# Turning k and x2 of each attention chunk by DMA on SyncE's queue, with ternary stores on GpSimd's queue

## The chip, the cores and the metric

The kernel runs on the 8 cores of one Trainium2 chip. Each core takes one sequence of 4096 tokens of 1024 features; nothing passes between cores. The time is that of the slowest core, in device microseconds. The engines of a core are TensorE (PE in the profile, PEld for its weight loads), VectorE (DVE), ScalarE (ACT), GpSimd (POOL) and SyncE (SP). Each runs its own program in order and waits on semaphores. DMAs are issued here from SyncE (SPq, the hardware queue) and from GpSimd (POOLq, the software queue).

## The reference

```
def attn(x):                      # per token t, per head of 64, 16 heads
    q, k, v = x @ W_q, x @ W_k, x @ W_v
    G += k (k . C)                # C, G, S are 64 x 64 states
    S += k k^T
    C += q v^T
    o = q . (S C - G)
    return o @ W_o
def ffn(x):                       # rows rounded to 8 bits, weights to -1, 0, 1 times a mean
    h = silu(bitlinear(x, w_gate)) * bitlinear(x, w_up)     # 1024 -> 4096
    return bitlinear(h, w_down)
x = layernorm(x + attn(x))
x = layernorm(x + ffn(x))
```

The scale of a ternary weight matrix is the mean of its absolute values, so all of a matrix is read once for the mean and once more for rounding.

## The kernel before

The sequence is cut into 32 chunks of 128 tokens (index c or i). The program has two parts. The first runs the attention over the chunks and, beside it, reads the three feed-forward matrices in 96 units of 128x1024, first for the sums (7 units a chunk, chunks 0 to 13), then for quantising (16 units in 3 chunks, chunks 14 to 31). The last 32 units belong to the down projection: their ternary values (`p0w8`, two buffers, 128 KB each) are stored in HBM (`w8_hbm`) from chunk 26 on. The second part is the feed-forward over the chunks; it turns its hidden rows by DMA on SyncE's queue already (`hqT`, line 303).

TensorE's order in the first part is written out by hand (its loop runs i from -2). In round i: the product U of chunk i (`scores("U", ...)`, left operand `x2T`), Q of chunk i+2 (`proj_T`, line 415), B of chunk i+1 (left operand `kT`), K of chunk i+2, O of chunk i (`o_T`), X2 of chunk i+1 (`x2`, reads `kc`), V of chunk i+1, the two state products (of `x2s` and `vc` into `pD`, of `kc` with itself into `pS`), and the output product of chunk i (`wo`, line 529). Between the state products and `wo` TensorE turns x2 of chunk i+1 (`x2_T`, line 448) and k of chunk i+2 (`k_T`, line 439), each with 8 transposes of 128x128 into a PSUM bank. Six banks `pb` are handed out in rotation (`bank_table`); a product takes its bank when whoever reads the bank's last content is done.

ScalarE copies the products out of PSUM: Q, K, O, X2 (into `x2s`), V, the two states, and the two turned chunks (`copy_T`: into `x2T`, and after its later weight units of the round into `kc`). Its `pump` does the weight units that fall to it, the first of a round before the copies of K, the others before the copy into `kc`.

VectorE in round i adds the output product to x of chunk i-1 (`residual1`, which frees the banks of `wo`), masks U of chunk i, takes the statistics, masks B of chunk i+1, normalises chunk i-1 (semaphore `v_nm`), and does its weight units.

SyncE in round i:

```
e.wait_ge(v_nm, i)
eng.dma_start(out=s1_hbm[(i - 1) * C:i * C, :], in_=x_c[(i - 1) % 3][:])
x_load(i + 2)     # waits until the store of this x_c buffer has landed
w8_stores(i)      # each waits for its unit
```

GpSimd loads the weight units into four buffers `p0in` (each load waits until the unit four before it is done), loads the transposed x (`xT`) for two chunks at a time, and computes the reciprocal root of the variance.

Of the kernel before, what the change touches and what calls it, by code (L numbers as in the profile page):

```python
# [9 lines left out]
BF16 = mybir.dt.bfloat16  # L10
# [5 lines left out]
D = 1024  # L16
# [7 lines left out]
NC = 32  # L24
# [43 lines left out]
def bank_table():  # L68

    banks = {}  # L70

    def use(kind, c, n):
        if 0 <= c < NC:
            for k in range(n):
                banks[kind, c, k] = len(banks) % 6

    for i in range(-2, NC):
        use("U", i, 4)
        if i == 14:
            use("sum", 0, 1)  # L80
        for c in q_chunks(i):
            use("Q", c, 2)
        use("B", i + 1, 4)
        use("K", i + 2, 2)
        use("O", i, 2)
        use("X", i + 1, 2)
        use("V", i + 1, 2)
        use("xT", i + 1, 1)
        use("kt", i + 2, 1)
        use("W", i, 2)  # L90
    return banks


def build_program():
# [21 lines left out]
    with ExitStack() as st:  # L116
        E = st.enter_context

        def sem(name):
            return E(nc.semaphore(name))  # L120

        def sems(name, n):
            return [sem(f"{name}{i}") for i in range(n)]
# [7 lines left out]
        d_s1l = sems("d_s1l", 4)  # L131
        d_wd = sems("d_wd", 4)
        d_y = sems("d_y", 2)
        d_hT = sems("d_hT", 4)

        t_Q, t_K, t_V, t_kt = sem("t_Q"), sem("t_K"), sem("t_V"), sem("t_kt")
        t_B, t_U, t_X, t_O = sem("t_B"), sem("t_U"), sem("t_X"), sem("t_O")
        t_XT, t_S, t_D, t_W, t_sum = sem("t_XT"), sem("t_S"), sem("t_D"), sem("t_W"), sem("t_sum")
        t_g, t_u, t_xT, t_d = sem("t_g"), sem("t_u"), sem("t_xT"), sem("t_d")

        v_init, v_B, v_U = sem("v_init"), sem("v_B"), sem("v_U")
# [3 lines left out]
        v_xs, v_xq, v_xT = sem("v_xs"), sem("v_xq"), sem("v_xT")  # L145
        v_dn, v_bn2, v_ag2, v_y = sem("v_dn"), sem("v_bn2"), sem("v_ag2"), sem("v_y")

        s_Q, s_K, s_V, s_kt = sem("s_Q"), sem("s_K"), sem("s_V"), sem("s_kt")
        s_X, s_O, s_XT = sem("s_X"), sem("s_O"), sem("s_XT")
        s_S, s_D = sem("s_S"), sem("s_D")  # L150
        s_rs, s_p1, s_w8 = sem("s_rs"), sem("s_p1"), sem("s_w8")
        s_sil, s_q1, s_xq1 = sem("s_sil"), sem("s_q1"), sem("s_xq1")
# [90 lines left out]
        def sync(eng):  # L243
            e = Lane(eng)
            eng.dma_start(out=trium[:], in_=trium_d).then_inc(d_trium, 16)
            eng.dma_start(out=ident[:], in_=ident_d).then_inc(d_ident, 16)

            def x_load(c):
                e.wait_ge(d_s1[c % 3], 16 * (c // 3))
                eng.dma_start(out=x_c[c % 3][:], in_=x_d[c * C:(c + 1) * C, :]  # L250
                              ).then_inc(d_x[c % 3], 16)

            def w8_stores(i):
                for u in quants_at(i):
                    if u >= 64:
                        ws, wn = unit_done(96 + u)
                        e.wait_ge(ws, wn)
                        eng.dma_start(out=w8_hbm[:, (u - 64) * D:(u - 63) * D],
                                      in_=p0w8[u % 2][:]).then_inc(d_w8[u % 2], 16)

            e.wait_ge(d_wv[1], 16)
            x_load(0)
            x_load(1)
            for i in range(NC):
                if i >= 1:
                    e.wait_ge(v_nm, i)
                    eng.dma_start(out=s1_hbm[(i - 1) * C:i * C, :], in_=x_c[(i - 1) % 3][:]
                                  ).then_inc(d_s1[(i - 1) % 3], 16)
                if i + 2 < NC:
                    x_load(i + 2)  # L270
                w8_stores(i)
            e.wait_ge(v_nm, NC)
            eng.dma_start(out=s1_hbm[(NC - 1) * C:NC * C, :], in_=x_c[(NC - 1) % 3][:]
                          ).then_inc(d_s1[(NC - 1) % 3], 16)


            e.wait_ge(t_W, 64)
            e.wait_ge(v_nm, 32)
            e.wait_ge(s_w8, NSQ)
            e.wait_ge(v_w8, 96 - NSQ)  # L280
            for i in range(3):
                e.wait_ge(d_s1[i], 16 * ((32 - i + 2) // 3))
            for i in range(2):
                e.wait_ge(d_w8[i], 16 * 16)

            def load(c):
                e.wait_ge(v_dn, 2 * (c - 4) + 2)
                eng.dma_start(out=s1x[c % 4][:], in_=s1_hbm[c * C:(c + 1) * C, :]
                              ).then_inc(d_s1l[c % 4], 16)

            load(0)
            load(1)
            for k in range(4):
                eng.dma_start(out=wds[:, k * 8192:(k + 1) * 8192],
                              in_=w8_hbm[:, k * 8192:(k + 1) * 8192]).then_inc(d_wd[k], 16)
            for c in range(NC + 2):
                if 2 <= c + 2 < NC:
                    load(c + 2)
                if c < NC:
                    e.wait_ge(t_d, 2 * (c - 1))  # L300
                    for j in range(4):
                        e.wait_ge(v_q2, 4 * c + j + 1)
                        eng.dma_start(out=hqT[c % 2][:, j * 1024:(j + 1) * 1024].rearrange(
                            "p (b t) -> p b t", b=8),
                            in_=hq[:, j * 1024:(j + 1) * 1024], transpose=True
                        ).then_inc(d_hT[j], 16)
                if c >= 2:
                    e.wait_ge(v_y, c - 1)
                    eng.dma_start(out=y_d[(c - 2) * C:(c - 1) * C, :], in_=r2t[c % 2][:]
                                  ).then_inc(d_y[c % 2], 16)  # L310
            e.wait_ge(d_y[0], 16 * 16)
            e.wait_ge(d_y[1], 16 * 16)


        def gpsimd(eng):
# [19 lines left out]
            def unit_load(n):  # L335
# [3 lines left out]
                if n >= NP0:  # L339
# [3 lines left out]
                              in_=W3[wi][b * 128:(b + 1) * 128, ss * D:(ss + 1) * D]  # L343
                              ).then_inc(d_p0[n % NP0], 16)

            def pump(i):
                for u in sums_at(i):
                    unit_load(u + NP0 - 1)
                for u in quants_at(i):
                    unit_load(96 + u + NP0 - 1)  # L350

            def rsqrt(c):

# [38 lines left out]
        def tensor(eng):  # L392
# [38 lines left out]
                    mm.then_inc(t_V, 1)  # L431
                    give("V", c, r, s_V, 2 * c + r + 1)

            def k_T(c):

                b = take("kt", c, 0).ap().bitcast(BF16)
                e.wait_ge(s_K, 2 * c + 2)
                for p in range(8):
                    mm = eng.transpose(b[:, p * 128:(p + 1) * 128],
                                       kT[c % 2][:, p * 128:(p + 1) * 128], ident[:])  # L440
                mm.then_inc(t_kt, 1)
                give("kt", c, 0, s_kt, c + 1)

            def x2_T(c):
                b = take("xT", c, 0).ap().bitcast(BF16)
                e.wait_ge(s_X, 2 * c + 2)
                for p in range(8):
                    mm = eng.transpose(b[:, p * 128:(p + 1) * 128],
                                       x2s[c % 2][:, p * 128:(p + 1) * 128], ident[:])
                mm.then_inc(t_XT, 1)  # L450
                give("xT", c, 0, s_XT, c + 1)

            def scores(kind, c, lhs, done, out_sem):

                for r in range(2):
# [13 lines left out]
            def x2(c):  # L469

                for r in range(2):
                    b = take("X", c, r)
                    e.wait_ge(v_B, 4 * c + 2 * r + 2)
                    e.wait_ge(s_kt, c + 1)
                    e.wait_ge(s_S, 2 * c)
                    for pp in range(4):
                        p = 4 * r + pp
# [59 lines left out]
            for i in range(-2, NC):  # L537
                cur, nxt, far = i >= 0, 0 <= i + 1 < NC, i + 2 < NC
                if cur:
                    e.wait_ge(s_XT, i + 1)  # L540
                    scores("U", i, x2T, t_U, v_U)
                if i == 14:
                    e.wait_ge(v_sc, 1)
# [19 lines left out]
                if nxt:  # L563
                    e.wait_ge(s_S, 2 * (i + 1))
                    state(i + 1, pS, kc, kc, t_S)
                    x2_T(i + 1)
                if far:
                    k_T(i + 2)
                if cur:
                    wo(i)  # L570

# [282 lines left out]
        def scalar(eng):  # L854
# [31 lines left out]
                    eng.copy(dst[:, r * 512:(r + 1) * 512], pb[BANK[kind, c, r]][:]  # L886
                             ).then_inc(out_sem, 1)

            def copy_T(kind, c, dst, done, out_sem):
                e.wait_ge(done, c + 1)  # L890
                eng.copy(dst[:], pb[BANK[kind, c, 0]].ap().bitcast(BF16)).then_inc(out_sem, 1)  # L891

            def copy_state(c, dst, bank, done, out_sem):

                e.wait_ge(done, c + 1)
# [6 lines left out]
            for i in range(-2, NC):  # L902
# [5 lines left out]
                pump(i, True)  # L908
                if far:
                    e.wait_ge(t_B, 4 * (i + 1))  # L910
                    e.wait_ge(t_kt, i + 1)
                    copies("K", i + 2, kT[i % 2], t_K, s_K)
                if cur:
                    e.wait_ge(t_W, 2 * i)
                    copies("O", i, oT, t_O, s_O)
                if nxt:
                    e.wait_ge(t_D, i)
                    e.wait_ge(t_XT, i)
                    copies("X", i + 1, x2s[(i + 1) % 2], t_X, s_X)
                    copies("V", i + 1, vc[(i + 1) % 2], t_V, s_V)  # L920
                if cur and nxt:
                    copy_state(i, db, pD, t_D, s_D)
                if nxt:
                    copy_state(i + 1, skb, pS, t_S, s_S)
                    e.wait_ge(t_U, 4 * (i + 1))
                    copy_T("xT", i + 1, x2T, t_XT, s_XT)
                pump(i, False)
                if far:
                    e.wait_ge(t_X, 2 * (i + 2))
                    e.wait_ge(t_S, i + 2)  # L930
                    copy_T("kt", i + 2, kc, t_kt, s_kt)

            e.wait_ge(t_W, 64)
            e.wait_ge(v_nm, 32)
# [74 lines left out]
```

## Time and profile before

| | us |
|---|---|
| median of 3 runs | 2183.0 (2177.25 to 2185.96) |
| profiled execution, own time | 2181.15 |
| its span, slowest core (core 1) | 2179.6 |
| spans of the eight cores | 2162.4 to 2179.6 |
| first part, to the first feed-forward product | 823 |
| TensorE busy | 2010.9 (92%) |
| VectorE, ScalarE, GpSimd busy | 1115.9, 816.3, 177.9 |

Times in the profile are counted from the start of the span of core 1. The idle time of an engine that waits for nothing urgent costs nothing; so the busy shares are read by stage, and the waits of TensorE are read beside the chain of work that released it.

### The profile page before, as it was taken

Reading aid. Unit: us, or ns where it says so; the run is one execution under the profiler, and the core shown is the slowest. Engines: PE = TensorE matmul, PEld = TensorE weight load, DVE = VectorE, ACT = ScalarE, POOL = GpSimd, SP = SyncE. Lnnn points to the kernel's source line nnn. Section 1 sums busy time; section 2 is a strip of 40 time slices with the busy share of each in tenths; the row PEclk is TensorE's granted clock in tenths of the full one; section 3 lists DMA queues with packets and bytes.
Section 4 is the critical chain, followed back from the end, with each engine's and each line's share of the span. In section 5 each row is a group of like instructions: output and inputs, shape, how many; then the busy total and the mean of one; then the engine's idle time right before and its main releaser. Section 6 shows DMA issues by size and latency. Waiting matters only on the chain.

```text
span 2179.6 us, 40286 instructions; the slowest of 8 cores (2162.4 to 2179.6 us)
## 1 busy us (share of the span) xinstructions
PE 2010.9 (92%) x15602; PEld 1111.8 (51%) x15602; DVE 1115.9 (51%) x1667; ACT 816.3 (37%) x1073; POOL 177.9 (8%) x348
## 2 busy tenths in 40 slices
PE   4698988989997848999999999999999999999998
PEld 3566766676765523444444444444444444444443
DVE  0355555777675564444544544554455454455443
ACT  1356555666564532232222223223222222322321
POOL 2022212112111110000000000000000000000000
PEclk9899999999998968999999999999999999999999
DMA  9787777767676453112112112111211211311121
GB/s 135 171 217 231 222 220 217 211 174 206 184 204 179 150 173 118 29 49 63 44 39 68 49 39 68 49 39 49 65 42 40 68 49 39 68 49 39 50 48 49
DMA packets 211867, 229.28 MB, mean 105 GB/s; under 512 B 141408, under 2 KB 170208, under 8 KB 211168
## 3 DMA queue, kind: packets, MB, share of 16 engines
q0 software_dynamic: 52608, 117.45, 21.6%
q1 hardware_dynamic: 159072, 109.24, 16.8%
q8 instruction: 128, 2.10, 0.4%
q14 instruction: 59, 0.48, 0.1%
HBM read 172.13 MB, written 37.75 MB: 96 GB/s over the span
## 4 chain that ended last, share of the span: by engine, by line
PE 80%; DMA 7%; ACT 4%; issue 4%; DVE 3%; another core or an unknown queue 1%; POOL 0%; DVEq 0%; SPq 0%; ACTq 0%; POOLq 0%
PE pg L595 20%; PE pu L595 20%; PE pd L605 20%; PE pb L415 9%; PE pb L428 4%; DMA wv_sb<-wv 2%; DMA w_hbm<-p0w 2%; PE pb L462 1%; PE pb L529 1%; ACT p0in L860 1%; DMA p0in<-wu 1%; DMA p0in<-wg 1%; ACT kc L891 1%; ACT skb L897 1%
## 5 line engine op out<-in xcount | busy, mean ns | idle before, releaser
L950 ACT ACTIVATE ht<-pg,cons,xsc 128x512 f32<-128x512 f32 x256 | 198.9, 777 | 819.9 <-PE pg L595 819.9
L595 PE MATMUL pg<-wgs,xqT 128*128 128x512 fp8e4 x2048 | 486.3, 380 | 5.2 <-DVE xqT L758 5.2
L765 DVE SCALAR_TENSOR_TENSOR ht<-pu,xsc,ht 128x512 f32<-128x512 f32 x256 | 192.1, 751 | 576.9 <-PE pu L595 576.6
L595 PE MATMUL pu<-wus,xqT 128*128 128x512 fp8e4 x2048 | 485.7, 380 | 0.0
L605 PE MATMUL pd<-wds,hqT 128*128 128x512 fp8e4 x2048 | 447.1, 379 | 0.0
L595 PEld LDWEIGHTS pu<-wus,xqT 128*128 128x128 bf16 x2048 | 201.0, 98 | 243.6 <-issue 3.5
L605 PEld LDWEIGHTS pd<-wds,hqT 128*128 128x128 bf16 x2048 | 200.4, 98 | 241.6
L595 PEld LDWEIGHTS pg<-wgs,xqT 128*128 128x128 bf16 x2048 | 199.4, 98 | 241.0 <-issue 8.1
L957 ACT ACTIVATE ht<-ht,cons,hsc 128x1024 f32<-128x1024 f32 x128 | 148.5, 1232 | 129.7 <-DVE hsc L784 129.7
L415 PE MATMUL pb<-xTb,wq_sb 128*128 128x128 bf16 x2048 | 148.5, 245 | 41.4 <-DMA wq_sb<-wq 26.8
L415 PEld LDWEIGHTS pb<-xTb,wq_sb 128*128 128x128 bf16 x2048 | 143.3, 112 | 45.3 <-issue 43.3
L770 DVE TENSOR_REDUCE amp<-ht 128x1 f32<-128x1024 f32 x128 | 156.1, 1219 | 13.9 <-DVE ht L765 0.9
L428 PE MATMUL pb<-wv_sb,xTb 128*128 128x512 bf16 x512 | 122.4, 394 | 15.2 <-ACT kT L886 14.8
L529 PE MATMUL pb<-wo_sb,oT 128*128 128x512 bf16 x512 | 117.8, 384 | 11.4 <-ACT oT L886 11.4
L634 DVE TENSOR_REDUCE p0acc<-p0in 128x1 f32<-128x1024 f32 x55 | 65.8, 1214 | 121.8 <-DMA p0in<-wg 50.3
L680 DVE TENSOR_TENSOR bts<-pb,trium_sb 128x512 bf16<-128x512 f32 x128 | 79.5, 683 | 95.0 <-PE pb L462 95.0
L415 PE MATMUL pb<-xTb,wk_sb 128*128 128x128 bf16 x2048 | 121.6, 220 | 5.3 <-DMA wk_sb<-wk 4.9
L789 DVE TENSOR_SCALAR hq<-ht 128x1024 bf16<-128x1024 f32 x128 | 88.8, 694 | 72.2 <-ACT ht L957 72.2
L415 PEld LDWEIGHTS pb<-xTb,wk_sb 128*128 128x128 bf16 x2048 | 115.9, 98 | 8.8 <-issue 5.6
L385 POOL TENSOR_SCALAR rstd<-bnmvb 128x1 f32<-128x1 f32 x32 | 7.1, 221 | 1336.2 <-DVE bnmvb L810 1336.2
L886 ACT CAST qT<-pb 128x512 bf16<-128x512 f32 x64 | 37.5, 586 | 160.7 <-PE pb L415 160.7
L680 DVE TENSOR_TENSOR uts<-pb,trium_sb 128x512 bf16<-128x512 f32 x128 | 80.4, 681 | 18.8 <-PE pb L462 18.7
(91 smaller groups left out, 1655.0 us busy)
## 6 DMA issues: line engine op xcount, KB each, us to landing
p0in<-wg POOLq DMA_DIRECT2D x64, 512.0 KB, 6.7
p0in<-wu POOLq DMA_DIRECT2D x64, 512.0 KB, 6.3
p0in<-wd POOLq DMA_DIRECT2D x64, 512.0 KB, 5.7
x_c<-x SPq DMA_DIRECT2D x32, 512.0 KB, 6.2
s_hbm<-x_c SPq DMA_DIRECT2D x32, 512.0 KB, 5.8
s1x<-s_hbm SPq DMA_DIRECT2D x32, 512.0 KB, 3.3
y<-r2t SPq DMA_DIRECT2D x32, 512.0 KB, 2.9
xTb<-xT POOLq DMA_DIRECT2D x16, 512.0 KB, 10.0
```

The costliest lines, as they stand in the source:

```text
L415: mm = eng.matmul(b[:, pp * 128:(pp + 1) * 128], w_sb[:, ic * D + p * 128:ic * D + (p + 1) * 128], xTb[c // 2 % 2][:, ic * 256 + xo:ic * 2 ...
L428: mm = eng.matmul(b[:], xTb[c // 2 % 2][:, ic * 256 + xo:ic * 256 + xo + 128], wv_sb[:, ic * D + r * 512:ic * D + r * 512 + 512], start=(i ...
L529: mm = eng.matmul(b[:], oT[:, p * 128:(p + 1) * 128], wo_sb[:, p * D + r * 512:p * D + r * 512 + 512], start=(p == 0), stop=(p == 7))
L595: mm = eng.matmul(ps[n % 2][:], xqT[c % 2][:, ic * 128:(ic + 1) * 128], ws[:, co:co + 512], start=(ic == 0), stop=(ic == 7))
L605: mm = eng.matmul(pd[dh][:], hqT[c % 2][:, kt * 128:(kt + 1) * 128], wds[:, kt * D + dh * 512:kt * D + dh * 512 + 512], start=(kt == 0), s ...
L634: eng.reduce_sum(p0acc[:, col:col + 1], p0in[u % NP0][:], axis=AX.X, apply_absolute_value=True).then_inc(v_rs, 1)
L680: eng.tensor_tensor(dst[:, g * 512:(g + 1) * 512], pb[BANK[kind, c, g]][:], trium[:], ALU.mult).then_inc(out_sem, 1)
L765: eng.scalar_tensor_tensor(hsl, pu[n % 2][:], xsc[:, 2 * (c % 4) + 1:2 * (c % 4) + 2], hsl, ALU.mult, ALU.mult).then_inc(v_h, 1)
L770: eng.reduce_max(amp[:, j:j + 1], ht[c % 2][:, j * 1024:(j + 1) * 1024], axis=AX.X, apply_absolute_value=True).then_inc(v_am, 1)
L789: eng.tensor_scalar(hq[:, j * 1024:(j + 1) * 1024], ht[c % 2][:, j * 1024:(j + 1) * 1024], -MAGIC, None, ALU.add).then_inc(v_q2, 1)
L950: eng.activation(ht[c % 2][:, p * 512:(p + 1) * 512], pg[n % 2][:], AF.Silu, bias=CZERO, scale=xsc[:, 2 * (c % 4):2 * (c % 4) + 1]).then_i ...
L957: eng.activation(hsl, hsl, AF.Identity, bias=CMAGIC, scale=hsc[:, 9:10]).then_inc(s_q1, 1)
```

## The change

The two turnings leave TensorE and ScalarE. SyncE issues two DMAs with transpose a chunk: `x2_T(i+1)` from `x2s` into `x2T` and `k_T(i+2)` from `kT` into `kc`, in its round i after the x load. TensorE's U waits for the semaphore of the first, its X2 for that of the second. The PSUM rotation has two banks a chunk less. The ternary stores move from SyncE's loop to GpSimd, where the store of unit u-1 is issued after the load that waits for the same unit.

```
@@ bank_table
-        use("xT", i + 1, 1)
-        use("kt", i + 2, 1)
@@ sync
-            def w8_stores(i):
-                for u in quants_at(i):
-                    if u >= 64:
-                        ws, wn = unit_done(96 + u)
-                        e.wait_ge(ws, wn)
-                        eng.dma_start(out=w8_hbm[:, (u - 64) * D:(u - 63) * D],
-                                      in_=p0w8[u % 2][:]).then_inc(d_w8[u % 2], 16)
+            def k_T(c):
+
+                e.wait_ge(s_K, 2 * c + 2)
+                e.wait_ge(t_X, 2 * c)
+                e.wait_ge(t_S, c)
+                eng.dma_start(out=kc.ap().rearrange("p (b t) -> p b t", b=8),
+                              in_=kT[c % 2][:], transpose=True).then_inc(d_kc, 16)
+
+            def x2_T(c):
+                e.wait_ge(s_X, 2 * c + 2)
+                e.wait_ge(t_U, 4 * c)
+                eng.dma_start(out=x2T.ap().rearrange("p (b t) -> p b t", b=8),
+                              in_=x2s[c % 2][:], transpose=True).then_inc(d_x2T, 16)
 
+            k_T(0)
             e.wait_ge(d_wv[1], 16)
             x_load(0)
             x_load(1)
+            x2_T(0)
+            k_T(1)
             for i in range(NC):
...
                 if i + 2 < NC:
                     x_load(i + 2)
-                w8_stores(i)
+                if i + 1 < NC:
+                    x2_T(i + 1)
+                if i + 2 < NC:
+                    k_T(i + 2)
@@ gpsimd
+            def w8_store(u):
+                if u >= 64:
+                    ws, wn = unit_done(96 + u)
+                    e.wait_ge(ws, wn)
+                    eng.dma_start(out=w8_hbm[:, (u - 64) * D:(u - 63) * D],
+                                  in_=p0w8[u % 2][:]).then_inc(d_w8[u % 2], 16)
+
             def pump(i):
...
                 for u in quants_at(i):
                     unit_load(96 + u + NP0 - 1)
+                    w8_store(u - 1)
+                    if u == 95:
+                        w8_store(u)
@@ tensor
-                    e.wait_ge(s_kt, c + 1)
+                    e.wait_ge(d_kc, 16 * (c + 1))
...
-                    e.wait_ge(s_XT, i + 1)
+                    e.wait_ge(d_x2T, 16 * (i + 1))
                     scores("U", i, x2T, t_U, v_U)
...
                     state(i + 1, pS, kc, kc, t_S)
-                    x2_T(i + 1)
-                if far:
-                    k_T(i + 2)
                 if cur:
                     wo(i)
@@ scalar
-                    e.wait_ge(t_kt, i + 1)
+                    e.wait_ge(d_kc, 16 * (i + 1))
...
-                    e.wait_ge(t_XT, i)
+                    e.wait_ge(d_x2T, 16 * i)
...
                     copy_state(i + 1, skb, pS, t_S, s_S)
-                    e.wait_ge(t_U, 4 * (i + 1))
-                    copy_T("xT", i + 1, x2T, t_XT, s_XT)
                 pump(i, False)
-                if far:
-                    e.wait_ge(t_X, 2 * (i + 2))
-                    e.wait_ge(t_S, i + 2)
-                    copy_T("kt", i + 2, kc, t_kt, s_kt)
```

## Rows read from the trace of the kernel before

**Rows 1.** Busy time by stage: stretch, length, engines, clock, DMA share, GB/s.

```profile
97.85:394.65 296.80, 267.08 (x3745) 201.16 (x3745) 166.19 (x232) 172.40 (x288) 65.23 (x124) 0.95 0.75 221
394.65:650.75 256.10, 238.01 (x3459) 177.70 (x3459) 187.07 (x259) 163.79 (x235) 50.83 (x94) 0.98 0.69 193
650.75:783.40 132.65, 102.88 (x1305) 73.31 (x1305) 74.70 (x105) 66.26 (x95) 19.48 (x37) 0.85 0.55 167
...
900.00:2150.00 1250.00, 1250.00 (x5966) 573.70 (x5964) 607.56 (x951) 356.34 (x388) 23.65 (x60) 1.00 0.19 49
```

**Rows 2.** Waits, 97.85 to 823: total us, times, longest.

```profile
PE pb L462 <- ACT kc L891: 56.9, 26, 5.3
...
DVE p0w L649 <- DMA w_hbm<-p0w: 41.8, 10, 9.2
...
ACT p0w L873 <- DMA w_hbm<-p0w: 24.5, 7, 10.3
```

**Rows 3.** TensorE's timeline, three chunks: start, us, operation, idle before.

```profile
260.15 3.73 PE L415 MATMUL pb<-xTb,wq_sb 128*128 128x128 bf16 x64
...
282.46 5.26 PE L415 MATMUL pb<-xTb,wq_sb 128*128 128x128 bf16 x64 [0.92 <-DVE x_c L688]
...
500.90 0.62 PE L462 MATMUL pb<-qT,x2T 64*128 64x128 bf16 x16
...
510.61 0.23 PE L479 MATMUL pb<-skb,qT 128*128 128x128 bf16 x1
...
515.71 0.62 PE L448 MATMUL pb<-ident_sb,x2s 128*128 128x128 bf16 x8
516.16 0.61 PE L439 MATMUL pb<-ident_sb,kT 128*128 128x128 bf16 x8
...
520.16 0.40 PE L462 MATMUL pb<-qT,x2T 64*128 64x128 bf16 x8
```

**Rows 4.** SyncE's timeline: start, us, issue.

```profile
508.97 0.33 SPq L267 DMA_DIRECT2D s_hbm<-x_c  x1
516.83 0.33 SPq L250 DMA_DIRECT2D x_c<-x  x1
...
666.22 12.63 SPq L258 DMA_DIRECT2D w_hbm<-p0w  x5
```

**Rows 5.** SyncE's waits, 97.85 to 394.65.

```profile
SPq L37 <- DMA s_hbm<-x_c: 67.7, 13, 8.3
```

**Rows 6.** SyncE's waits, 394.65 to 650.75.

```profile
SPq L37 <- DMA s_hbm<-x_c: 59.3, 12, 7.5
```

**Rows 7.** Landing of x loads (first) and x stores (second), 97.85 to 394.65.

```profile
DMA to landing us min/median/max: 4.9/6.7/9.2
...
DMA to landing us min/median/max: 2.9/5.8/8.6
```

**Rows 8.** Landing of x loads, 394.65 to 650.75.

```profile
DMA to landing us min/median/max: 4.4/6.1/8.8
```

**Rows 9.** Chain that ended last, 640 to 823: start, us, what.

```profile
674.17 1.29 DVE p0w L649
675.53 1.69 DMA w_hbm<-p0w
...
692.99 5.17 DMA w_hbm<-p0w
...
751.66 8.21 DMA w_hbm<-p0w
```

**Rows 10.** The turning of the feed-forward stage, issues (ns) and landing.

```profile
L303 SPq DMA_TRANSPOSE hqT<-hq x128: 1216/1231/2257, 859.3 to 2153.8; - x128
...
DMA to landing us min/median/max: 2.7/2.9/5.0
```

**Rows 11.** Busy time while only turnings are under way, columns as in rows 1.

```profile
1020.00:1024.00 4.00, 4.00 (x20) 1.77 (x19) 1.63 (x3) 1.64 (x2) 0.00 (x0) 1.00 0.86 195
```

**Rows 12.** DMA issues of the page: size, median us to landing.

```profile
p0in<-wd POOLq DMA_DIRECT2D x64, 512.0 KB, 5.7
```

More of the change, by code:

```diff
@@ L133, in build_program @@
         d_y = sems("d_y", 2)
+        d_kc, d_x2T = sem("d_kc"), sem("d_x2T")
         d_hT = sems("d_hT", 4)
-        t_Q, t_K, t_V, t_kt = sem("t_Q"), sem("t_K"), sem("t_V"), sem("t_kt")
+        t_Q, t_K, t_V = sem("t_Q"), sem("t_K"), sem("t_V")
         t_B, t_U, t_X, t_O = sem("t_B"), sem("t_U"), sem("t_X"), sem("t_O")
-        t_XT, t_S, t_D, t_W, t_sum = sem("t_XT"), sem("t_S"), sem("t_D"), sem("t_W"), sem("t_sum")
+        t_S, t_D, t_W, t_sum = sem("t_S"), sem("t_D"), sem("t_W"), sem("t_sum")
         t_g, t_u, t_xT, t_d = sem("t_g"), sem("t_u"), sem("t_xT"), sem("t_d")
@@ L146, in build_program @@
         v_dn, v_bn2, v_ag2, v_y = sem("v_dn"), sem("v_bn2"), sem("v_ag2"), sem("v_y")
-        s_Q, s_K, s_V, s_kt = sem("s_Q"), sem("s_K"), sem("s_V"), sem("s_kt")
-        s_X, s_O, s_XT = sem("s_X"), sem("s_O"), sem("s_XT")
+        s_Q, s_K, s_V = sem("s_Q"), sem("s_K"), sem("s_V")
+        s_X, s_O = sem("s_X"), sem("s_O")
         s_S, s_D = sem("s_S"), sem("s_D")
@@ L432, in v_proj @@
                     give("V", c, r, s_V, 2 * c + r + 1)
[L434 to L451, printed above, removed]
             def scores(kind, c, lhs, done, out_sem):
@@ L887, in copies @@
                              ).then_inc(out_sem, 1)
-            def copy_T(kind, c, dst, done, out_sem):
-                e.wait_ge(done, c + 1)
-                eng.copy(dst[:], pb[BANK[kind, c, 0]].ap().bitcast(BF16)).then_inc(out_sem, 1)
             def copy_state(c, dst, bank, done, out_sem):
```

## The prediction

> **What bounds the kernel now.** I read four views in this order: the busy times by stage, the waits, one chunk on TensorE's timeline, and SyncE's queue. In the stage table [rows 1] the borders are the starts of the first U product of chunks 1, 14, 26 and 31. So 13 chunks with weight sums took 296.80 us (22.83 each), 12 with quantising 256.10 (21.34 each), and 5 with ternary stores 132.65 (26.53 each). The feed-forward stage shows TensorE busy in all of its 1250 us; the change touches nothing in it. In the chunk loop TensorE is the engine that the others wait on, with holes. The largest hole is named in the waits [rows 2]: TensorE waited 56.9 us, in 26 chunks, for the copy that ends k's turning on ScalarE (`kc`), because that copy stands behind ScalarE's weight units and holds a PSUM bank that the second half of U needs.
>
> One clean chunk shows the work itself [rows 3]: U at 500.90, next U at 520.16, so 19.26 us, of which the two turnings, at 515.71 and 516.16, take 0.45 each. Without them TensorE needs 19.26 - 0.90 = 18.36 us a chunk.
>
> **What the change removes.** Per chunk 16 transposes on TensorE (0.90 us) and two copies on ScalarE, and with them the wait of 56.9 us. If nothing took their place, that is 32 x 0.90 + 56.9 = 86 us. I book none of it in the sum: from below it is worth nothing if TensorE then waits for the DMA instead, from above 86. The rest decides which.
>
> **What it adds, and where.** SyncE runs one program in order. In round i it waits for the normalised chunk i-1, stores it, waits until that store has landed (the x buffer is reused), issues the load of x for chunk i+2, and only then turns x2 of chunk i+1, and after it k of chunk i+2. U of chunk i+1 waits for that x2. So the first product of every chunk now hangs on this chain:
>
> 1. U's start to the store's issue. DVE masks U, does the statistics, masks B and normalises; the store goes out at 508.97 [rows 4], 8.07 us after U's start at 500.90 [rows 3].
> 2. Store's issue to the load's issue. SyncE waited for the store 67.7 us in 13 chunks [rows 5] and 59.3 in 12 [rows 6]; with 0.33 for the issue that is 5.54 and 5.27 us. In the chunk shown it was 516.83 - 508.97 = 7.86 [rows 4].
> 3. Load's issue to the turned x2. The load lands after 6.7 us in the first stage [rows 7] and 6.1 in the second [rows 8] (medians). The turning sits behind it in the same queue. That such a thing waits its turn is seen today: four ternary stores were issued right behind an x load; they landed after 5.17 to 8.21 us, a later one of the same 128 KB after 1.69 [rows 9]. For the turning itself the feed-forward stage has the same operation on the same shape (128x1024 bf16), issued from the same queue: 1231 ns of SyncE, 2.9 us to landing [rows 10]. Four run back to back at 0.86 of the DMA engines [rows 11], one every 1.231 us at the least, so one needs 0.86 x 1.231 = 1.06, say 1.1 us of all engines. There the other queue was idle; in the chunk loop the DMA engines are busy 0.75 and 0.69 of the time [rows 1] and GpSimd's loads share them, so I take twice that, 2.2 us (an estimate). Landing after the load's issue: 6.7 + 2.2 = 8.9, and 6.1 + 2.2 = 8.3. Bounds: 2.9 from below, if it did not queue at all; from above the slowest x load, 9.2 [rows 7], and the slowest turning, 5.0 [rows 10], 14.2 together.
> 4. TensorE's clock. The 64 pieces of one Q product took 3.73 us; those of another, begun after a wait of 0.92 us, took 5.26 [rows 3]: the first is the clock's upper level, 2.4 GHz, the second partly the lower, 1.2. A wait of some 4 us at every U would put that loss of 1.5 us into link 1, since B comes after Q. Below it is nothing.
>
> Sum: 8.07 + 1.5 + 5.54 + 8.9 = 24.0 us a chunk with sums, 8.07 + 1.5 + 5.27 + 8.3 = 23.1 with quantising. TensorE's own 18.36 + 1.5 is less, so the chain is the bound and the removed work is saved only into the wait. The difference is 13 x 1.2 + 12 x 1.8 = 15 + 22 = 37 us.
>
> The Trainium skill, "VectorE: DVE Perf Modes", section "The three transpose paths", speaks against this change: it puts a 128x128 bf16 transpose at 390 ns on TensorE and 1309 ns by DMA, and advises TensorE where a result in PSUM will do. An estimate from that page, 8 blocks at 1309 ns = 10.5 us in place of 2.2 behind the load, would give a chunk of over 32 us and a total near 2430. The trace disagrees with the size: eight blocks land in 2.9 us, since the 16 engines work together.
>
> **The other new waits.** k's turning follows x2's on SyncE. It waits for the state product of chunk i+1, which precedes 515.71 [rows 3], 14.8 us after U, so SyncE is there later anyway; behind it stands only the next store, due 8 us into the next chunk. Its result is needed by X2 of chunk i+2, 510.61 - 500.90 = 9.7 us after the next U, and lands about 2 us after x2's: nothing is added; if it were 8 us later, X2 would wait for it. x2's source is ready in time: its two casts follow X2, which begins at 510.61 [rows 3], and SyncE is free for it only after 516.83. The six-bank rotation loses two banks a chunk; U then takes banks of X and V, copied long before, and Q still those of the output product, as now.
>
> **Ternary stores on GpSimd.** There each follows the load that is issued on the same unit's completion, so GpSimd waits no longer than now. Today DVE and ScalarE wait 41.8 and 24.5 us for these stores [rows 2]. Today SyncE's stretch for one chunk is 12.63 us [rows 4], after the x store's landing (2.9 at the least [rows 7]): 16 us. On GpSimd the first store needs no such landing, but each lands behind a 512 KB load that takes 5.7 [rows 12]: two in turn, each with two issues (0.7 by SyncE's 0.33, an estimate) and 1.3 of quantising [rows 9], are 2 x 7.7 = 15 us. I take 0. Bounds: the stage falls from 26.53 to the 23.1 of the other chunks, -17; or the 17 waits behind 66.3 us each grow by 5.7 - 1.69 = 4 us, +68.
>
> **The start.** x2 of chunk 0 goes behind two x loads, with weights still arriving; U of chunk 0 comes later, but the weights hold what follows it. I take 0; from above 13 us, two x loads in turn at 6.7.
>
> **Rivals.**
> - *The turning comes in time (faster).* If links 2 and 3 stay under 18.36 - 8.07 = 10.3 us, U never waits. For it: the shortest store wait (the landing was 2.9 at least in the first stage) and the shortest load, 4.9 [rows 7], plus 1.1 are 9. Against: the means make 14.4 and 13.6. Some chunks will be so, not most. Then a chunk takes about 20.4 with sums (an estimate, 1 us above the DMA work: 0.75 x 22.83 + 2 x 1.1 = 19.3) and 19.5 with quantising (1.1 above TensorE's 18.36): 13 x -2.4 + 12 x -1.8 = -53, 2130 us. The decision is at a chunk of about 22.1 us. The Trainium skill, "Advanced Engine Details and Errata", section "X-Bar Transpose (TRN2)", would have it so: it calls DMA transposes as fast as regular DMAs, 350 to 400 GB/s, by which 256 KB is under 0.8 us, an estimate. The trace disagrees: 195 GB/s [rows 11].
> - *Even.* The turning costs its bare 1.1 us behind the load: a chunk is 22.9 and 22.0, 13 x 0.1 + 12 x 0.7 = +10 us, 2193.
> - *The small pieces of the turning share badly with GpSimd's large ones.* Then it takes the slowest row, 5.0 [rows 10], behind the load: 26.8 and 25.9, +52 and +55 us, 2290. For it: the loads of weight units go out on GpSimd as DVE frees their buffers, after it normalises, so at just that time; against: four buffers allow no more than four.
> - *The stores decide.* -17 or +68 as above; small beside the others unless the upper bound is met.
>
> **The numbers.** The profiled execution took 2181.15 us, span 2179.6; the median of the three runs is 2183.0, 1.9 higher. 2181 + 37 = 2218, on the scale of the median 2220. About 0.5% (11 us) can be told from no change. Chances: the chain as summed 0.47 (its own range 2195 to 2250), shared badly or stores worse 0.13, even 0.16, in time 0.24. Range 2140 to 2290: it leaves out about 1 in 10 on each side. Slower by over 0.5%: 0.60; within: 0.16; faster: 0.24.
>
> **What the changed profile would show.** If right: the waits of TensorE's U product name the DMA of `x2T`, 3 to 5 us in most chunks; SyncE's queue shows each turning right after an x load; chunks of 23 to 24 us; Q products near 5.3 us; no wait on `kc`. The DMA share in the loop rises by about 0.1. The turning lands 7 to 10 us after the x load's issue. The ternary stores land after 5 to 6 us instead of 3.9, and the five chunks stay near 26.5. The feed-forward stage stays at 1250 us. Wrong would be: chunks near 20 us with no wait on `x2T`, or a chunk over 26, or a loss at the start of over 10 us.

## The result, and the profile after

The changed kernel takes 2298.6 us (median of 4 runs) beside 2181.8 us before: ratio 1.0523, 95% interval 1.0484 to 1.0562. It is slower by 117 us where 37 were forecast, and 9 us above the top of the range. One of the four executions, at 2426 us, fell in a slower state with a lower granted clock on all cores; the ratios, and the times given below for the other kernels, are of executions outside it. A kernel below that has no ratio is given with the time of its profiled execution alone.

By stage, with the borders of [rows 1]: the starts of U of chunks 1, 14, 26 and 31. The profile after is that of core 3. These are its busy times (stretch, length, PE, PEld, DVE, ACT, POOL, clock, DMA share, GB/s):

```profile
106.32:418.68 312.36, 256.31 (x3537) 191.56 (x3537) 168.02 (x235) 149.06 (x262) 65.78 (x125) 0.92 0.93 232
418.68:759.16 340.48, 243.04 (x3267) 182.87 (x3268) 187.53 (x258) 142.55 (x210) 51.18 (x94) 0.86 0.83 165
759.16:895.50 136.34, 96.66 (x1233) 68.17 (x1234) 74.11 (x102) 56.19 (x83) 32.01 (x60) 0.84 0.69 177
```

| stage | before, us | after, us | difference | forecast |
|---|---|---|---|---|
| to U of chunk 1 | 97.9 | 106.3 | +8.5 | 0 (to 13) |
| 13 chunks with sums | 296.8 (22.83 each) | 312.4 (24.03) | +15.6 | +15 |
| 12 chunks quantising | 256.1 (21.34) | 340.5 (28.37) | **+84.4** | +22 |
| 5 chunks with stores | 132.7 (26.53) | 136.3 (27.27) | +3.7 | 0 |
| U of chunk 31 to the first gate product | 39.7 | 42.0 | +2.3 | 0 |
| feed-forward, to the end of the span | 1356.5 | 1358.7 | +2.2 | 0 |

Most of the miss lies in one row: 62 of the 80 us by which the loss exceeds the forecast. The start has another 8.5. The quantising chunks lost the most, although there the DMA engines moved least: 165 GB/s against 193 before, at a busy share of 0.83 against 0.69.

The waits after, 97.85 to 938 (total us, times, longest), answer to [rows 2]:

```profile
PE pb L464 <- DMA x2T<-x2s: 167.1, 28, 13.8
DVE p0w L648 <- DMA w_hbm<-p0w: 59.2, 14, 12.7
ACT p0w L872 <- DMA w_hbm<-p0w: 47.2, 8, 12.7
```

The wait on `kc` is gone and that on `x2T` has taken its place, three times as long. One quantising chunk on TensorE, to be read beside [rows 3], and on SyncE, beside [rows 4]:

```profile
592.54 1.04 PE L464 MATMUL pb<-qT,x2T 64*128 64x128 bf16 x16 [8.31 <-DMA x2T<-x2s]
593.51 6.10 PE L436 MATMUL pb<-xTb,wq_sb 128*128 128x128 bf16 x64
...
623.28 1.04 PE L464 MATMUL pb<-qT,x2T 64*128 64x128 bf16 x16 [9.54 <-DMA x2T<-x2s]
```

```profile
603.34 0.33 SPq L275 DMA_DIRECT2D s_hbm<-x_c  x1
606.15 0.33 SPq L249 DMA_DIRECT2D x_c<-x  x1
606.95 1.98 SPq L263 DMA_TRANSPOSE x2T<-x2s  x1
```

The chain that ended last has that turning, and the one of the chunk before, as one piece each (start, us):

```profile
577.48 14.71 DMA x2T<-x2s
...
606.95 15.98 DMA x2T<-x2s
```

The order is the one forecast: U 592.54, store 603.34 (10.80 later), load 606.15 (2.81), turning issued 606.95 (0.80), landed 622.93 (15.98), U 623.28 (0.35). The store and its wait were shorter than forecast, the turning far longer. The turning's landing is the time from its issue until its result has arrived; here it is over the chunks with sums (first line) and with quantising (second):

```profile
DMA to landing us min/median/max: 6.3/9.3/12.9
...
DMA to landing us min/median/max: 6.2/14.7/18.0
```

SyncE's waits for the x store in the same two stretches, beside [rows 5] and [rows 6]:

```profile
SPq L37 <- DMA s_hbm<-x_c: 58.2, 13, 10.1
...
SPq L37 <- DMA s_hbm<-x_c: 34.4, 12, 4.0
...
SPq L37 <- ACT x2s L885: 2.2, 7, 0.5
```

The last line is a link that the prediction did not have: in 7 of the 12 quantising chunks, the one shown among them, SyncE was through with store and load just before ScalarE had cast x2, and waited for that. It cost 2.2 us in all, but a still shorter store would have gained nothing there.

What fills those 15 us is seen in the DMA queues. First the changed kernel from 586 to 589, while both turnings of a round are under way and GpSimd (q0) has weight loads; then the kernel before from 1020 to 1024, where SyncE's queue (q1) has only turnings, the stretch of [rows 11] (packets, MB, share of 16 engines):

```profile
DMA packets 499, 0.27 MB, mean 90 GB/s; under 512 B 460, under 2 KB 460, under 8 KB 499
...
q1 hardware_dynamic: 454, 0.11, 79.7%
q0 software_dynamic: 45, 0.16, 44.3%
```

```profile
q1 hardware_dynamic: 3125, 0.78, 86.2%
```

Alone, q1 moves 3125 packets of 256 bytes in 4 us, 781 a us. Beside the loads it moves 454 in 3 us, 151 a us, and both queues together only 90 GB/s. From 586 to 592.5 TensorE, VectorE and ScalarE do nothing; it is the DMA that is slow.

### The profile page after: what moved, and what is told of

It is laid out like the page before. It is cut to its first block, busy times and chain, and to the rows that moved or that the text cites. A ratio compares the mean times of both kernels' runs of the same rounds, so it can differ in the third digit from the quotient of the medians.

```text
span 2296.2 us, 39358 instructions; the slowest of 8 cores (2256.8 to 2296.2 us)
## 1 busy us (share of the span) xinstructions
PE 2000.0 (87%) x15090; PEld 1103.6 (48%) x15090; DVE 1116.5 (49%) x1667; ACT 758.0 (33%) x1009; POOL 195.8 (9%) x380
## 4 chain that ended last, share of the span: by engine, by line
PE 71%; DMA 22%; DVE 4%; issue 2%; ACT 1%; POOL 0%; SPq 0%; DVEq 0%; POOLq 0%; ACTq 0%
PE pg L594 19%; PE pu L594 19%; PE pd L604 19%; DMA x2T<-x2s 14%; PE pb L436 8%; DMA s_hbm<-x_c 4%; DMA w_hbm<-p0w 2%; PE pb L464 2%; DMA wk_sb<-wk 2%; DVE bts L679 1%; PE pb L449 1%; PE pb L531 1%; DMA kc<-kT 1%; PE pt L581 1%; DVE x_c L703 1%
## 5 line engine op out<-in xcount | busy, mean ns | idle before, releaser
L436 PE MATMUL pb<-xTb,wq_sb 128*128 128x128 bf16 x2048 | 162.3, 258 | 32.1 <-DMA wq_sb<-wq 26.1
L464 PE MATMUL pb<-qT,x2T 64*128 64x128 bf16 x512 | 27.9, 269 | 182.8 <-DMA x2T<-x2s 182.7
L436 PEld LDWEIGHTS pb<-xTb,wq_sb 128*128 128x128 bf16 x2048 | 157.1, 120 | 37.0 <-issue 36.2
L769 DVE TENSOR_REDUCE amp<-ht 128x1 f32<-128x1024 f32 x128 | 156.1, 1220 | 13.9 <-DVE ht L764 0.9
```

What stands on the lines that cost most here:

```text
L436: mm = eng.matmul(b[:, pp * 128:(pp + 1) * 128], w_sb[:, ic * D + p * 128:ic * D + (p + 1) * 128], xTb[c // 2 % 2][:, ic * 256 + xo:ic * 2 ...
L464: mm = eng.matmul(b[:, pp * 128:(pp + 1) * 128], lhs[ro, sl], qT[c % 3][ro, sl], start=True, stop=True)
L769: eng.reduce_max(amp[:, j:j + 1], ht[c % 2][:, j * 1024:(j + 1) * 1024], axis=AX.X, apply_absolute_value=True).then_inc(v_am, 1)
```

## The experiments

Of each edit only the lines that matter are shown; a remark behind # says which engine runs a line.

**1. The loads cut to an eighth.** Loads of weight units after the first four are 128 columns wide; the rest of each unit is old data.

```
-                eng.dma_start(out=p0in[n % NP0][:],
-                              in_=W3[wi][b * 128:(b + 1) * 128, ss * D:(ss + 1) * D]
+                w = D if n < NP0 else 128
+                eng.dma_start(out=p0in[n % NP0][:, 0:w],
+                              in_=W3[wi][b * 128:(b + 1) * 128, ss * D:ss * D + w]
```

> The changed kernel with every weight-unit load after the first four cut from 1024 to 128 columns (64 KB in place of 512; the rest of the unit keeps old values, so the ternary weights are not those of the reference). If the turning is slow by itself, x2's turning still lands 10 us or more after its issue. If it is slow only beside GpSimd's loads, it lands 4 to 6 us after it, the wait of U on it (183 us) falls under 30, and the time to about 2100 to 2140.

Measured: 2079 us. The landing of x2's turning, sums and quantising, and what is left of U's wait (102.56 to 780):

```profile
DMA to landing us min/median/max: 4.3/5.0/7.0
...
DMA to landing us min/median/max: 4.5/5.4/6.4
```

```profile
PE pb L465 <- DMA x2T<-x2s: 6.0, 6, 1.8
```

A chunk takes 18.53 us with sums and 18.69 with quantising, beside the 18.36 that the prediction gave for TensorE alone. The turning is far quicker without the large loads, and with SyncE's order unchanged (store, load, turning) it comes in time once the loads are small.

**2. x2's turning ahead of the x load.**

```
-                if i + 2 < NC:
-                    x_load(i + 2)
                 if i + 1 < NC:
                     x2_T(i + 1)
+                if i + 2 < NC:
+                    x_load(i + 2)
```

> The changed kernel with x2's turning issued ahead of the x load, so that it waits neither for the x store's landing nor behind the load. Theory of the prediction (the place in SyncE's queue is what makes it late): it is issued about 12 us after U's start, lands 3 to 5 us later, U hardly waits: 2110 to 2160. Rival (the turning itself is slow while GpSimd's loads are under way, as the trace of the changed kernel suggests: 84 ns a 256-byte packet beside loads, 20 ns alone): it still lands 8 to 14 us after its issue, chunks of 23 to 28 us, 2230 to 2290.

Measured: ratio 1.0083 to before, 1.0053 to 1.0113; 2201 us. Neither expectation holds: it lies between. Landing of x2's turning from its own issue, sums and quantising, U's wait and SyncE's wait for x2's casts:

```profile
DMA to landing us min/median/max: 5.6/9.2/10.6
...
DMA to landing us min/median/max: 4.6/10.4/13.5
```

```profile
PE pb L464 <- DMA x2T<-x2s: 76.5, 23, 7.2
```

```profile
SPq L37 <- ACT x2s L885: 119.9, 30, 12.5
```

The order in SyncE's queue was worth 98 us, so the place in the queue matters. With sums the landing is the same as behind the load (9.2 beside 9.3 us); the gain of 2 us a chunk comes from the issue, which is 13.0 us after U's start on average in place of 14.8. With quantising the issue hardly moves (13.5 in place of 13.9), and the landing falls from 14.7 to 10.4: some 4 us of it went with the place behind the x load, and the larger part stayed without it. Chunks are 21.96 and 23.58 us.

**3. The loads held back while x2 is turned**, in rounds 14 to 25.

```
                 for u in quants_at(i):
+                    if i < 26:
+                        e.wait_ge(d_x2T, 16 * (i + 2))
                     unit_load(96 + u + NP0 - 1)
```

> The changed kernel in which GpSimd, in the rounds 14 to 25 (quantising, no stores), issues the round's weight-unit loads only after x2's turning of that round has landed. All bytes are loaded, but not beside that turning. If the loads are what makes it slow there, x2 lands 5 to 8 us after its issue in place of 14.7, and a chunk takes 23 to 26 us in place of 28.4 (the loads, now late, hold VectorE): 2240 to 2275. If something else in the quantising stage is, it still lands after 12 us or more, and the time is 2300 or above.

Measured: 2310 us. Landing of x2's turning in the quantising chunks, and the waits there:

```profile
DMA to landing us min/median/max: 3.8/5.1/6.5
```

```profile
PE pb L438 <- DVE x_c L689: 97.0, 11, 10.7
DVE p0lo L645 <- DMA p0in<-wu: 79.5, 8, 12.4
DVE p0lo L645 <- DMA p0in<-wg: 48.0, 4, 13.5
...
PE pb L466 <- DMA x2T<-x2s: 3.9, 2, 2.6
```

The landing fell from 14.7 to 5.1 us, with every byte still loaded and the x load still ahead: GpSimd's loads beside it are the cause. The expected gain in time did not come. A quantising chunk takes 28.58 us, because VectorE now waits for the late loads and TensorE waits 97 us for VectorE. Held back in this way the loads cost as much as the slow turning had; another place for them in the chunk was not tried.

**4. The cost by itself: two loads beside the feed-forward turnings of the kernel before.**

```
+                if c + 2 < NC:
+                    e.wait_ge(v_q2, 4 * (c + 2) + 1)
+                    for m in range(2):
+                        e.wait_ge(d_mix[m], 16 * c)
+                        eng.dma_start(out=mix[m][:], in_=W3[m][0:128, 0:D]
+                                      ).then_inc(d_mix[m], 16)
```

> The kernel before, with two loads of 512 KB from HBM added on GpSimd's queue in each feed-forward chunk but the first two, issued when the first of the chunk's four turnings is; nothing reads them, and the down projection that needs the turnings comes 28 us later, so the time stays near 2182 us. It measures the disputed cost by itself. If turning and loads only share the DMA engines by their work (4 x 1.1 us for the turnings and about 3.5 us for 1 MB), all is landed in about 8 us and the median landing of a turning goes from 2.9 us to 4 or 5. If they slow each other beyond that, the turnings land 6 us or more after their issue, and the small packets take 50 ns or more each in place of 20.

Measured: 2184 us, unchanged. Landing of the turnings, beside 2.7/2.9/5.0 in [rows 10]:

```profile
DMA to landing us min/median/max: 2.8/5.7/10.0
```

The queues in one chunk, while the loads are under way (1020 to 1026) and after them (1026 to 1029):

```profile
DMA packets 976, 1.21 MB, mean 202 GB/s; under 512 B 722, under 2 KB 722, under 8 KB 976
...
q0 software_dynamic: 283, 1.04, 73.1%
q1 hardware_dynamic: 693, 0.17, 22.5%
...
q1 hardware_dynamic: 2755, 0.69, 124.2%
q0 software_dynamic: 5, 0.01, 0.7%
```

Over these 6 us the turnings move 693 packets, 116 a us; once the loads are out, 2755 in 3 us, 918 a us. Most of the 693 fall at the two ends of the stretch. In its middle, from 1021 to 1024, the turnings all but stop, and the next three chunks show the same:

```profile
q0 software_dynamic: 156, 0.60, 81.6%
q1 hardware_dynamic: 32, 0.00, 0.6%
```

So in this stage a turning in effect waits until GpSimd's queue is nearly empty, and then takes its own time. That may also be why the sums are milder: there GpSimd issues its loads three in one burst, here VectorE's units, some 2 us apart, keep a load under way for more of the turning. (Whether that spacing is the whole difference between the stages was not tried.)

**5. The same two loads one after the other.**

```
                     for m in range(2):
                         e.wait_ge(d_mix[m], 16 * c)
+                        e.wait_ge(d_mix[0], 16 * (c + m))
```

> As the run with two added loads beside each feed-forward chunk's turnings, the same bytes, but the second load is issued when the first has landed, as the quantising chunks space theirs. If it is the time for which GpSimd's queue holds any load that keeps the turnings back, their median landing rises above the 5.7 us of the two loads together, the longest above 10. If it is the bytes, it stays at 5 to 6 and the longest at 10. The time stays near 2182 us.

Measured: 2191 us, one run, beside 2183. The landing, and the queues from 1027 to 1031, when only the first load is under way:

```profile
DMA to landing us min/median/max: 2.7/6.0/9.0
```

```profile
DMA packets 142, 0.44 MB, mean 109 GB/s; under 512 B 36, under 2 KB 36, under 8 KB 142
...
q0 software_dynamic: 107, 0.43, 74.6%
q1 hardware_dynamic: 35, 0.00, 0.5%
```

Inconclusive on what it was made for: the median rose a little, the longest fell from 10.0 to 9.0, and in four chunks in a row the second load went out (in the first at 1032.8) only when the turnings were nearly over. It shows something else. One load of 512 KB holds the turnings back as much as two: beside it they move 35 packets in 4 us.

**6. The loads in pieces of 1 KB.**

```
+                for k in range(4):
+                    eng.dma_start(out=p0in[n % NP0][:, k * 256:(k + 1) * 256],
+                                  in_=W3[wi][b * 128:(b + 1) * 128,
+                                             ss * D + k * 256:ss * D + (k + 1) * 256]
+                                  ).then_inc(d_p0[n % NP0], 16)
```

> The changed kernel with each weight-unit load issued as four loads of 256 columns, so that GpSimd's queue has the same bytes in pieces of 1 KB in place of 4 KB. If the turning's small pieces take turns one for one with the loads' pieces, each turn is now a quarter as long: x2 lands 6 to 9 us after its issue in the quantising chunks in place of 14.7, and the time falls to about 2220. If what costs is the change from one queue to the other, or the bytes beside it, the landing stays at 12 us or more and the time at 2280 to 2320.

Measured: 2338 us. Landing with sums and with quantising:

```profile
DMA to landing us min/median/max: 8.8/12.1/15.6
...
DMA to landing us min/median/max: 5.8/11.6/15.2
```

Better by 3 us where it was worst, worse by 3 where it was milder (chunks of 29.06 and 25.70 us). Turns taken one for one would have made both much shorter, so that reading finds no support. But each unit now takes four issues on GpSimd, which also spreads the loads over time, and the two effects are not separated.

**7. The stores alone.** The kernel before with only the GpSimd part of the change.

```
-                w8_stores(i)                  # SyncE
+                    w8_store(u - 1)           # GpSimd, after unit_load
+                    if u == 95:
+                        w8_store(u)
```

> The kernel before with the ternary stores alone moved to GpSimd's queue; both turnings stay on TensorE. The prediction booked this at 0: about 2182 us, the five chunks with stores near 26.5 us each. Rival, each store lands behind a 512 KB load and the 17 waits of DVE and ScalarE on stores (66 us) grow by up to 4 us each: 2200 to 2250, and the move is a part of the 117 us lost. If the later landing is outweighed by the earlier issue: 2165 to 2175.

Measured: ratio 1.0036, 1.0019 to 1.0052: 8 us lost, not the 0 booked and far from the bound of 68. Stores land after 4.5 us at the median, where 5.7 was taken:

```profile
DMA to landing us min/median/max: 1.9/4.5/7.7
```

**8. k alone by DMA**, x2 as before.

```
-                if i + 1 < NC:
-                    x2_T(i + 1)               # SyncE
+                    x2_T(i + 1)               # TensorE, copy on ScalarE
```

> The changed kernel with only k turned by DMA; x2 stays on TensorE and ScalarE. Its result is not needed for about 11 us after its issue, so both theories have TensorE gain: 32 x 0.45 us and most of the 57 us that it waited for the copy into kc. Theory of the prediction: 2110 to 2140. Rival (loads and turning slow each other): the same gain less what the slowed loads of weight units cost on DVE, 2130 to 2190, and kc still lands 8 us or more after its issue.

Measured: ratio 0.9908, 0.9881 to 0.9935; 2162 us: faster than both kernels. The chunks take 22.46 and 19.79 us. kc lands after 6.2 us at the median, not the 8 or more of the second expectation, and is rarely missed. With quantising:

```profile
DMA to landing us min/median/max: 5.4/6.7/15.6
```

That median hides two kinds. Five of these twelve turnings took 12.1 to 15.6 us, each with a load of GpSimd issued within 1 us of it; the other seven took 5.4 to 6.7, one of them with such a load. In this kernel there is one turning a chunk, so the slow kind does not need a second turning beside it.

What is left of TensorE's waits is mainly for VectorE, which waits for loads (98 to 799):

```profile
PE pb L428 <- DVE x_c L689: 49.1, 16, 9.7
```

**9. k alone, stores left on SyncE.**

```
-                    w8_store(u - 1)           # GpSimd
+                w8_stores(i)                  # SyncE, ahead of k_T(i + 2)
```

> k alone turned by DMA, x2 on TensorE, and the ternary stores left on SyncE, ahead of k's turning. If the stores' move cost what it cost alone (about 8 us), this is 2150 to 2158 us against 2162 with the stores on GpSimd; if k's turning, now late in the five last chunks, is missed by X2, 2165 to 2180.

Measured: ratio 0.9938, 0.9916 to 0.9961; 2170 us. The 8 us did not come back; beside k's turning the place of the stores is not told apart (the intervals overlap).

**10. No DMA, ScalarE's copy into kc first.** The kernel before with two steps exchanged.

```
-                pump(i, False)
                 if far:
                     ...
                     copy_T("kt", i + 2, kc, t_kt, s_kt)
+                pump(i, False)
```

> The kernel before, with no turning by DMA, and ScalarE's copy into kc put ahead of its later weight units of the round. If the gain of k turned by DMA alone (2162 us) came from the end of the 57 us wait for this copy, and not from the 29 us of TensorE's transposes, this gives as much or more without any DMA: 2130 to 2165. Rival: the weight units, 1 us later each round, hold VectorE or the loads instead, 2165 to 2185.

Measured: ratio 0.9934, 0.9907 to 0.9961; 2164 us, the same as experiment 8 within the intervals. The waits, 95.86 to 802:

```profile
PE pb L415 <- DVE x_c L688: 48.5, 18, 7.5
```

No wait on `kc` is left, and the same 49 us of waiting for VectorE stands in its place as in experiment 8. So the gain from k's turning by DMA can be had without a DMA: it was the copy behind the weight units, and hardly TensorE's transposes, that cost the time.

## Why the prediction was wrong

**The direction, and most of the chain, held.** U of a chunk hung on store, load and turning in SyncE's order; the removed work was worth nothing because TensorE waited; nothing in the loop waited for k's turning; the feed-forward stage stayed. Links 1 and 2 together, U's start to the turning's issue, came out as forecast: 14.8 us on average with sums and 13.9 with quantising, where 15.1 and 14.8 had been added up. "x2's source is ready in time" was a near thing, as the waits for its casts show.

**The step that failed is link 3, the turning's own term.** The prediction doubled the bare 1.1 us for sharing: "so I take twice that, 2.2 us (an estimate)". Measured from the load's issue to the landing, link 3 is about 9.8 us with sums (9.3 and some 0.5 between the issues; 8.9 forecast) and 15.2 with quantising (8.3 forecast). So the prediction's own sign of being wrong came, a chunk over 26 us: 28.37. The estimate shared the DMA engines by their busy share; beside loads the turning drops from 781 packets a us to 151 in the changed kernel, five times slower, and to almost none in experiments 4 and 5. Link 3 was also put down, in the main, to the wrong neighbour, the x load ahead in the same queue, after the ternary stores of [rows 9]. Experiment 2 takes that load from ahead of the turning: with sums the landing stays, with quantising 10.4 of the 14.7 us do. Experiments 1 and 3 take GpSimd's large loads away, with the x load left ahead, and it falls to 5.

**The forecast of the sums was right by two misses.** Link 2 was shorter than taken, 58.2 / 13 + 0.33 = 4.8 us against 5.54 (and 34.4 / 12 + 0.33 = 3.2 against 5.27 with quantising), perhaps because the store now meets fewer loads, which was not tried; link 3 was longer. That the two cancel is luck.

**The clock's term was about right.** Link 1 was 9.4 us on average with sums and 9.9 with quantising, against 8.07 + 1.5; the 10.80 of the chunk shown is one of its longest. There, after a wait of 8.31 us, Q takes 6.10 us, at a granted clock of 0.59: near the lower level, 1.2 GHz, for most of it. It is a consequence: a longer wait brings a slower Q, and Q is in the chain.

**The rivals.** "The small pieces of the turning share badly with GpSimd's large ones" names the true cause, with 2290 us near the 2299 measured, but it had 0.13 together with worse stores, since I counted that at most four loads can be in flight and took that for a limit on the harm. Experiment 5 shows that one is enough. Its price of 5.0, the slowest turning in a stage without such loads, held for neither stage: it gave +52 and +55 us where +15.6 and +84.4 came, so that its total is so near is luck. "In time" needed the loads gone. The rule by which it would have come true (the Trainium skill, "Advanced Engine Details and Errata", section "X-Bar Transpose (TRN2)", DMA transposes as fast as regular ones) does not agree with the trace beside loads: 0.11 MB in 3 us from 586 to 589. The advice of the Trainium skill, "VectorE: DVE Perf Modes", section "Rules for kernel authors", to turn 128x128 on TensorE where PSUM will do, agrees with the trace for x2; for k the two ways came out alike (experiments 8 and 10, 2162 and 2164 us).

**The small terms.** The stores were booked at 0 and cost 8 us alone (experiment 7); the five chunks with stores lost 3.7 in the changed kernel. The start was booked at 0 and cost 8.5.

## What to carry to other kernels

A row for an operation holds for the company it was measured in: the turning's 2.9 us came from a stretch with the other queue empty, and beside GpSimd's loads it was two to five times that (5.7 to 14.7). Before a transfer is put on the chain that sets the end, see which queue is busy in that stretch and for how long it stays non-empty, not its mean share. And look at the wait that the change would remove: here an exchange of two steps on ScalarE gave as much as the best use of the DMA.

## What the runs showed of the hardware

Transposing DMAs on SyncE's queue lose far more beside GpSimd's plain loads than a share by busy time would take. In the feed-forward stage the loads move on and the turnings all but stop: 32 small packets for 156 large ones with two loads (1021 to 1024, experiment 4), 35 for 107 with one (1027 to 1031, experiment 5). In the changed kernel both crawl: 454 for 45 from 586 to 589, together 90 GB/s, where turnings alone moved 195 over a stretch with gaps. As soon as the turnings are out, from 593 to 594, the loads alone move

```profile
DMA packets 112, 0.39 MB, mean 393 GB/s; under 512 B 16, under 2 KB 16, under 8 KB 112
```

The busy shares from 586 to 589 add to more than 1 (0.80 and 0.44). A busy share near 1 is then no sign that much is moved. The Trainium skill, "DMA: Bandwidth & Descriptors", section "Queues, rings and completion order", has each engine take turns between the queues that have work, a packet of some 9 to 17 descriptors at a time. One fixed turn would give one ratio of small to large packets; the stretches give 0.2, 0.3 and 10, so the trace does not agree with that as the whole account, if SyncE's queue held work throughout, which no view here shows. Why the turnings stop in one stage and both queues crawl in the other stays open, and whether the same loads on another queue than GpSimd's would do it was not tried.
